# Turning row maxima without a negation, two-step head sums on GpSimd, and a context split shared in halves

## The chip, the cores and the metric

The kernel runs on one core of a Trainium2 chip. The metric is the device time of one execution in microseconds. Three executions of the kernel before took 1130.72, 1132.65 and 1134.04 us; the median is 1132.65 us.

## The reference, cut to what matters

```python
x = x + xattn(layernorm(x), ctx, ctx, wq, bq, wk, bk, wv, bv, wo, bo)
x = x + ffn(layernorm(x), w_gate, w_up, w_down)

# xattn: x is 8 x 224 x 512, ctx is 8 x 750 x 512, 16 heads of 32
qh, kh, vh = proj(q, wq, bq), proj(k, wk, bk), proj(v, wv, bv)
scores = einsum('bhqd,bhkd->bhqk', qh, kh) / sqrt(32)
probs = softmax(scores, axis=-1)
concat = einsum('bhqk,bhkd->bhqd', probs, vh).transpose(0, 2, 1, 3).reshape(B, S, 512)
return concat @ wo.T + bo

# ffn: blockwise FP4 quantise-dequantise of both sides of every product
h = silu(fp4_linear(x, w_gate)) * fp4_linear(x, w_up)
return fp4_linear(h, w_down)
```

Everything is float32. The kernel splits each operand of the projections into a rounded high part and a low part (value minus high part) and adds three products (high by high, high by low, low by high).

## The kernel before, in words

Three blocks run one after the other; at a block's end all engines wait for each other.

**prepare** (L185 to L429) normalises x, projects the queries of all 8 batches and stores them in HBM as `q_s`. For each batch TensorE turns the normalised x (L410) and multiplies (lines L95 to L97 of the helper `split_products`), ScalarE takes the high part of the turned x (L296) and of the queries (L330), VectorE the low parts (L363, L390). In the first four batches ScalarE and VectorE also split two 128x512 chunks each of the key and value weights (L305, L372). In the trace these weights have the name `early_w`. GpSimd first writes ones into two rows of all 16 pieces of `kstack` (L280). SyncE (SP) waits at the end until every store has landed.

**attend** (L498 to L1192) works through 8 batches of 4 units. A unit is a group g of four heads. `kstack` holds, for a unit's four heads, the keys' high part twice and their low part once, stacked on 96 partitions, and two rows of ones; `qstack` holds the queries in the same way and, against the rows of ones, the negative row maximum, again in a high and a low part. So a product of the two (L1048, `score_bank`) is the score minus its maximum, and ScalarE only takes the exponential (L858). The unit's steps:

- TensorE computes the scores of the NEXT unit once more without the rows of ones, by eight tiles (four heads by two halves of the queries), two multiplications each (L1027, `max_banks`), and VectorE takes the maximum of each tile (L920, `mx`). Three of the eight tiles are made early, at the end of the unit before: two ahead of the products with the values, one behind the sums. A tile shares its bank with the tile two before it and waits for that one's maximum.
- VectorE negates the maxima, high part (L950) and low part (L953), into `neg`; TensorE turns `neg` (L1082) into a spare corner of the bank of the odd tiles; ScalarE copies the rows out as `mrow` (L826); SP moves them into `qstack` with two DMAs (L631). The second early tile waits until ScalarE has read the corner.
- Between these, key and value pieces of later units fill TensorE's time, cut in quarters (`unit_plan`, L449, spreads them over 16 slots; the turn follows the last slot's fills). A key piece is split by ScalarE (L812) and VectorE (L961) and SP stacks it by twelve DMAs (L623).
- At the end, the products of probabilities and values (L1176) and then the softmax denominators: the six 125x224 pieces of a head's probabilities are added on another engine and the result is multiplied by ones (L1186, `side_bank<-half_sum,ones`), the four heads side by side in 32 columns each. In group 0 GpSimd makes one addition a head, from six pieces to three (L761), and TensorE multiplies three chunks. In groups 1 to 3 a head takes three additions, from six pieces to one: heads 0 to 2 on GpSimd (L769, L773, L776), head 3 on VectorE (L934, L939, L942); TensorE multiplies one chunk.
- In group 0 the next batch's context is split: ScalarE the high part in four chunks (L807), GpSimd the low part of chunks 0 to 2 (L754), VectorE of chunk 3 (L911). For batch 0 this happens at the start of attend, before the first key product.

SP is one queue in program order: a DMA behind a waiting one waits with it. With every group it loads queries, stores the attention, stores quantised weights, waits for `mrow`, and only then stacks the keys.

**feed_forward** (L1195 on) is not touched by the change.

## Time and profile before

| | us |
|---|---|
| median of three executions | 1132.65 |
| the profiled execution | 1133.28 |
| its span, first to last instruction | 1131.5 |
| prepare, from the trace | 0 to 73.4 |
| attend | 73.4 to 710.4 |
| of it batches 1 to 6, each between two like points of the trace | 75.5 each |
| feed_forward | 710.4 to 1131.5 |

TensorE is busy 92% of the span, VectorE 71%, ScalarE 46%, GpSimd 49%. The profiled execution lies 1.8 us above its span, and 0.6 us above the median. "Busy" of TensorE counts an instruction until its modelled end, and consecutive ones overlap, so small waits are best seen in the distance between starts.

### The profile page before, as it was taken

To read this page: it belongs to the slowest core of one execution; us is meant where nothing else is said; L and a number is where in the kernel's file an instruction comes from. 1 tells how busy PE (TensorE), PEld (TensorE's weight loads), DVE (VectorE), ACT (ScalarE), POOL (GpSimd) and SP (SyncE) were. 2 spreads that over 40 slices of the span, in tenths; PEclk is the share of its full clock that TensorE was granted. 3 is DMA by queue.
4 is the path that set the end of the run, shared out by engine and by line. 5 is a ranking of instruction groups with operands and counts; after the bars stand their busy time and mean duration, and the time that the engine had idled before them with its cause. 6 is when DMAs were issued, how large, how long until landed. Compare 5 with 4: busy or idle time off the path is not lost. (4 is left out here: it accounts for less than half of the span.)

```text
span 1131.5 us, 21124 instructions
## 1 busy us (share of the span) xinstructions
PE 1045.3 (92%) x7004; PEld 874.3 (77%) x7004; DVE 799.3 (71%) x1215; ACT 515.9 (46%) x964; POOL 550.6 (49%) x452
## 2 busy tenths in 40 slices
PE   5977999999999999999999998387999999999996
PEld 5876888778778787787787866276888888888885
DVE  6946688677787886877878865588666666666643
ACT  3432554654645546546455445544333333333321
POOL 4010765864756658647566567244333333333311
PEclk9988999999999999999999997599999999999998
DMA  8666265364453652634536336610212122111000
GB/s 275 194 181 148 74 180 150 81 168 112 128 159 101 175 152 76 170 112 126 162 100 175 100 96 208 218 56 29 66 57 68 64 65 73 56 56 56 28 19 28
DMA packets 93213, 128.48 MB, mean 114 GB/s; under 512 B 13680, under 2 KB 52976, under 8 KB 93168
## 3 DMA queue, kind: packets, MB, share of 16 engines
q1 hardware_dynamic: 93168, 127.90, 39.2%
q8 instruction: 26, 0.43, 0.2%
q14 instruction: 19, 0.16, 0.0%
HBM read 63.53 MB, written 27.23 MB: 80 GB/s over the span
## 5 line engine op out<-in xcount | busy, mean ns | idle before, releaser
L920 DVE TENSOR_REDUCE mx<-max_banks 112x1 f32<-112x752 f32 x256 | 231.3, 933 | 77.4 <-PE max_banks L1027 77.0
L858 ACT ACTIVATE probs<-score_bank 125x448 f32<-125x448 f32 x384 | 202.9, 541 | 95.9 <-PE score_bank L1048 92.2
L1027 PE MATMUL max_banks<-kstack,qstack 96*112 96x376 f32 x512 | 137.5, 360 | 20.4 <-DVE mx L920 10.8
L1048 PE MATMUL score_bank<-qstack,kstack 98*125 98x224 f32 x768 | 152.3, 287 | 3.0 <-DMA qstack<-mrow 1.4
L1048 PEld LDWEIGHTS score_bank<-qstack,kstack 98*125 98x125 f32 x768 | 131.9, 191 | 22.5 <-ACT probs L858 7.0
L95 PE MATMUL gu_banks<-w_hi,yT_hi 128*128 128x512 f32 (+1 forms) x336 | 126.2, 376 | 2.5 <-DVE raw_buf L1525 2.5
L97 PE MATMUL gu_banks<-w_hi,yT_lo 128*128 128x512 f32 (+1 forms) x336 | 124.7, 371 | 0.0
L769 POOL TENSOR_TENSOR half_sum<-probs 125x448 f32<-125x448 f32 x72 | 83.7, 1162 | 77.3 <-ACT probs L858 77.3
L1027 PEld LDWEIGHTS max_banks<-kstack,qstack 96*112 96x112 f32 x512 | 77.8, 180 | 51.9 <-DVE mx L920 24.4
L147 POOL TENSOR_TENSOR code_h<-raw_buf,ninv_h 128x1408 f32<-128x1408 f32 x14 | 37.8, 2698 | 127.2 <-DVE ninv_h L139 127.2
L95 PE MATMUL side_bank<-ctx_hi,early_w 128*128 128x376 f32 (+1 forms) x256 | 88.4, 345 | 6.9 <-POOL ctx_lo L754 6.8
L773 POOL TENSOR_TENSOR half_sum<-half_sum,probs 125x448 f32<-125x448 f32 x72 | 89.0, 1236 | 6.8
L96 PE MATMUL gu_banks<-early_w,yT_hi 128*128 128x512 f32 x224 | 87.3, 390 | 0.0
L96 PE MATMUL side_bank<-ctx_lo,early_w 128*128 128x376 f32 (+1 forms) x256 | 86.7, 339 | 0.0
L97 PE MATMUL side_bank<-ctx_hi,early_w 128*128 128x376 f32 (+1 forms) x256 | 86.6, 338 | 0.0
L147 POOL TENSOR_TENSOR code_w<-wt,ninv_w 128x512 f32<-128x512 f32 x33 | 35.0, 1061 | 101.5 <-DVE ninv_w L139 101.5
L1176 PE MATMUL side_bank<-probs,v_sb 125*32 125x224 f32 x1536 | 81.0, 360 | 0.1
L172 POOL TENSOR_TENSOR wt<-code_w,scale_w 128x512 f32<-128x512 f32 x33 | 35.0, 1062 | 89.0 <-DVE code_w L164 89.0
L95 PE MATMUL side_bank<-early_w,ctx_hi 128*125 128x512 f32 x192 | 76.2, 397 | 0.0
L97 PE MATMUL side_bank<-early_w,ctx_lo 128*125 128x512 f32 x192 | 75.7, 395 | 0.0
L96 PE MATMUL side_bank<-early_w,ctx_hi 128*125 128x512 f32 x192 | 75.7, 394 | 0.0
L95 PEld LDWEIGHTS gu_banks<-w_hi,yT_hi 128*128 128x128 f32 x336 | 63.2, 188 | 11.9 <-DVE raw_buf L1525 3.1
(135 smaller groups left out, 2396.7 us busy)
## 6 DMA issues: line engine op xcount, KB each, us to landing
kstack<-kT_hi SPq DMA_DIRECT2D x256, 93.8 KB, 2.2
raw_buf<-ctxT SPq DMA_DIRECT2D x8, 1500.0 KB, 7.0
kstack<-kT_lo SPq DMA_DIRECT2D x128, 93.8 KB, 2.2
qstack<-q_s SPq DMA_DIRECT2D x96, 112.0 KB, 2.3
w_s<-w_T SPq DMA_DIRECT2D x33, 256.0 KB, 2.2
wt<-w_items SPq DMA_DIRECT2D x8, 1024.0 KB, 5.6
early_w<-w_s SPq DMA_DIRECT2D x4, 1024.0 KB, 7.8
late_lo<-w_s SPq DMA_DIRECT2D x5, 768.0 KB, 7.2
```

The lines of the kernel that those rows point to most:

```text
L95: nc.tensor.matmul(out, w_hi, m_hi, start=start and first, stop=False)
L96: nc.tensor.matmul(out, w_hi, m_lo, start=False, stop=False)
L97: ins = nc.tensor.matmul(out, w_lo, m_hi, start=False, stop=stop and last)
L147: self.nc.gpsimd.tensor_tensor(by_block(self.code[:, 0:width]), by_block(src), self.wide(self.ninv, slot, width // BLK), ALU.mult).then_in ...
L172: self.nc.gpsimd.tensor_tensor(by_block(dst[:, c0:c0 + w]), by_block(self.code[:, c0:c0 + w]), scale.to_broadcast((P, w // BLK, BLK)), ALU ...
L769: nc.gpsimd.tensor_tensor(two, probs[:, h, 0:2 * SQ], probs[:, h, 2 * SQ:4 * SQ], ALU.add).then_inc(pool_added, 1)
L773: nc.gpsimd.tensor_tensor(two, two, probs[:, h, 4 * SQ:6 * SQ], ALU.add).then_inc(pool_added, 1)
L858: nc.scalar.activation(probs[:, h, 2 * cp * SQ:2 * (cp + 1) * SQ], score_banks[(HALF * h + cp) % 2][0:CH, 0:2 * SQ], ACT.Exp, scale=SCORE_ ...
L920: nc.vector.reduce_max(mx[:, 2 * h + t:2 * h + t + 1], max_banks[0:QT, t, :, 0:KH], AX.XY).then_inc(max_ready, 1)
L1027: last = nc.tensor.matmul(max_banks[0:QT, t, s, 0:KH], qstack[0:96, g, h, t * QT:(t + 1) * QT], kstack[0:96, g, h, k0:k0 + KH], start=True ...
L1048: last = nc.tensor.matmul(score_banks[(HALF * h + cp) % 2][0:CH, k * SQ:(k + 1) * SQ], kstack[0:STACK, g, h, c * CH:(c + 1) * CH], qstack[ ...
L1176: nc.tensor.matmul(side_banks[bank][h * DK:(h + 1) * DK, 0:SQ], v_sb[:, c, g * P + h * DK:g * P + (h + 1) * DK], probs[:, h, c * SQ:(c + 1 ...
```

## The change

What it does, part by part:

1. *Maxima.* TensorE turns `mx` itself, 8 columns in place of 16. ScalarE writes `row_hi` with scale -1, VectorE writes `row_lo` from the bank and `row_hi` (`row_rest`), and only then are the rows ready. The two negations are gone. The turn now stands in front of the last slot's fills.
2. *Sums.* In groups 1 to 3 GpSimd sums all four heads, by two additions each, and leaves two chunks; TensorE multiplies two chunks by ones. VectorE's three additions are gone.
3. *Context.* VectorE splits chunks 0 and 1, then GpSimd chunks 2 and 3 (it waits for VectorE's two). For batch 0 all of it moves into prepare, behind batch 6 of the queries. For this `kstack` is cut into an early and a late half, the late one made in attend.
4. *Prepare.* The low parts of the key and value weights move from VectorE to GpSimd; GpSimd writes 8 pieces of ones instead of 16 there, and the other 8 in attend; the waits for the stores' landing move to the first users in attend.
5. *SP.* In group 0 the key stack goes ahead of the maxima's rows.

```diff
@@ prepare @@
-            for g in range(G):
+            for g in range(G // 2):
                 for h in range(HG):
                     wait(pool, stack_ready, g * HG + h)
-                    pool.memset(kstack[96:STACK, g, h, :].bitcast(F32), 1.0).then_inc(stack_ready, 1)
+                    pool.memset(early_kstack[96:STACK, g, h, :].bitcast(F32), 1.0).then_inc(stack_ready, 1)
...
+            for n in range(KC + 2):
+                weights_lo(n)
             quant.ratios(pool, 0, 0, wt[:, :], 512)
+            for n in range(KC + 2, 2 * KC):
+                weights_lo(n)
             quant.values(pool, 0, 0, wt[:, :], 512)
+            for c in range(2, KC):
+                pool.wait_ge(ctx_hi_ready, c + 1)
+                nc.gpsimd.tensor_tensor(ctx_lo[:, c, :], ctx_raw[:, c, :], ctx_hi[:, c, :].bitcast(F32),
+                                        ALU.subtract).then_inc(ctx_lo_ready, 1)
...
+                if b == B - 2:
+                    act.wait_ge(first_ctx_loaded, 16)
+                    for c in range(KC):
+                        nc.scalar.activation(ctx_hi[:, c, :], ctx_raw[:, c, :], ACT.Copy
+                                             ).then_inc(ctx_hi_ready, 1)
...
-                if b < 4:
-                    weights_lo(b)
...
-            sp.wait_ge(item_stored, 16)
-            sp.wait_ge(first_ctx_loaded, 16)
-            sp.wait_ge(q_stored[0], 32 * (B // 2))
-            sp.wait_ge(q_stored[1], 32 * (B // 2 - 1) + 32 * G)
@@ unit_plan @@
         if op[0] in ("max", "scores"):
+            if next_unit and slot == slots - 1:
+                plan.append(main[end])
             plan += fills[slot * len(fills) // slots:(slot + 1) * len(fills) // slots]
@@ attend, SP @@
             load_items(0)
+            sp.wait_ge(q_stored[0], 32 * (B // 2))
+            sp.wait_ge(q_stored[1], 32 * (B // 2 - 1) + 32 * G)
...
+                    if with_k and g == 0:
+                        sp.wait_ge(k_split, v[g]["k"])
+                        stack_k(gg)
                     if not (last and g == G - 1):
                         sp.wait_ge(mrow_ready, v[g]["m"])
                         stack_m((g + 1) % G)
-                    if with_k:
+                    if with_k and g > 0:
@@ attend, GpSimd @@
+                pool.wait_ge(ctx_lo_dve, b * 2 + 2)
+                for c in range(2, KC):
...
                 nc.gpsimd.tensor_tensor(two, two, probs[:, h, 4 * SQ:6 * SQ], ALU.add
-                                        ).then_inc(pool_added, 1)
-                pool.wait_ge(pool_added, n + 2)
-                nc.gpsimd.tensor_tensor(half_sum[:, h, 0:SQ], half_sum[:, h, 0:SQ],
-                                        half_sum[:, h, SQ:2 * SQ], ALU.add).then_inc(sums_ready, 1)
+                                        ).then_inc(sums_ready, 1)
...
-                    for h in range(POOL_HEADS[g]):
-                        full_sums(b, g, h)
+                    for h in range(HG):
+                        pair_sums(b, g, h)
@@ attend, ScalarE and VectorE @@
-                nc.scalar.activation(mrow[:, :], max_turned, ACT.Copy).then_inc(mrow_ready, 1)
+                nc.scalar.activation(row_hi[:, :], max_turned, ACT.Copy, scale=-1.0).then_inc(row_hi_ready, 1)
...
+            def row_rest(V):
+                dve.wait_ge(row_hi_ready, V + 1)
+                nc.vector.scalar_tensor_tensor(out=row_lo[:, :], in0=max_turned, scalar=-1.0,
+                                               in1=row_hi[:, :].bitcast(F32), op0=ALU.mult,
+                                               op1=ALU.subtract).then_inc(mrow_ready, 1)
...
                     if has_early(g, last):
-                        early_maxima(b * G + (g + 2), range(EARLY))
+                        early_maxima(b * G + (g + 2), range(EARLY_FIRST))
                     if g == 0 and not last:
-                        split_ctx_end(b + 1)
+                        split_ctx(b + 1)
+                    if has_early(g, last):
+                        early_maxima(b * G + (g + 2), range(EARLY_FIRST, EARLY))
@@ attend, TensorE @@
-                nc.tensor.transpose(max_turned, neg[:, :], identity[0:QT, 0:QT]
+                nc.tensor.transpose(max_turned, mx[:, :], identity[0:QT, 0:QT]
...
-                    chunks = 1 if g > 0 else HALF
+                    chunks = SUM_CHUNKS[g]        # (3, 2, 2, 2)
```

TensorE at the end of group 1 of batch 0, before. `L97 side_bank<-ctx_hi,early_w` ends a quarter of a key piece, L1082 is the turn, L1048 a pair of scores, L1027 the maximum's tiles, L1176 the products with the values, L1186 the sums:

```order
L1048 MATMUL score_bank<-qstack,kstack 125x224 x2
L95 MATMUL side_bank<-ctx_hi,early_w 128x374
L96 MATMUL side_bank<-ctx_lo,early_w 128x374
L97 MATMUL side_bank<-ctx_hi,early_w 128x374
L1082 MATMUL max_banks<-identity,neg 16x112
L1048 MATMUL score_bank<-qstack,kstack 125x224 x2
L1027 MATMUL max_banks<-kstack,qstack 112x376 x4
L1176 MATMUL side_bank<-probs,v_sb 32x224 x24
L1186 MATMUL side_bank<-half_sum,ones 32x224 x4
L1027 MATMUL max_banks<-kstack,qstack 112x376 x4
```

The same place of the changed kernel:

```order
L1024 MATMUL score_bank<-qstack,early_kstack 125x224 x2
L1054 MATMUL max_banks<-identity,mx 8x112
L95 MATMUL side_bank<-ctx_hi,early_w 128x374
L96 MATMUL side_bank<-ctx_lo,early_w 128x374
L97 MATMUL side_bank<-ctx_hi,early_w 128x374
L1024 MATMUL score_bank<-qstack,early_kstack 125x224 x2
L1003 MATMUL max_banks<-late_kstack,qstack 112x376 x4
L1150 MATMUL side_bank<-probs,v_sb 32x224 x24
L1158 MATMUL side_bank<-half_sum,ones 32x224 x8
L1003 MATMUL max_banks<-late_kstack,qstack 112x376 x4
```

The turn has moved up by three multiplications, and the sums are eight instead of four (the trace counts each of these float32 multiplications twice).

VectorE from the last maximum of group 1 of batch 0 to the early maxima, before; `REGISTER_ALU` and `ISA` rows are register work:

```order
L920 TENSOR_REDUCE mx<-max_banks 112x1
L950 TENSOR_TENSOR neg<-zeros,mx 112x8
L953 SCALAR_TENSOR_TENSOR neg<-mx,neg 112x8
L933 ISA
L934 TENSOR_TENSOR half_sum<-probs 125x448
L959 REGISTER_ALU
L961 SCALAR_TENSOR_TENSOR kT_lo<-side_bank,bk_sb,kT_hi 128x374
L937 REGISTER_ALU
L938 ISA
L939 TENSOR_TENSOR half_sum<-half_sum,probs 125x448
L941 REGISTER_ALU
L942 TENSOR_TENSOR half_sum<-half_sum 125x224
```

The same stretch of the changed kernel:

```order
L923 TENSOR_REDUCE mx<-max_banks 112x1
L933 SCALAR_TENSOR_TENSOR row_lo<-max_banks,row_hi 8x112
L939 REGISTER_ALU
L941 SCALAR_TENSOR_TENSOR kT_lo<-side_bank,bk_sb,kT_hi 128x374
L922 ISA
L923 TENSOR_REDUCE mx<-max_banks 112x1
```

Between the last maximum of a unit and the first early one of the next, five operations besides the key's low part have become one.

GpSimd in prepare, before and changed:

```order
L280 MEMSET kstack 2x750 x16
L147 TENSOR_TENSOR code_w<-wt,ninv_w 128x512
L172 TENSOR_TENSOR wt<-code_w,scale_w 128x512
L192 UNCONDITIONAL_BRANCH
```

```order
L275 MEMSET early_kstack 2x750 x8
L281 TENSOR_TENSOR early_w<-wraw_kv,early_w 128x512 x6
L147 TENSOR_TENSOR code_w<-wt,ninv_w 128x512
L281 TENSOR_TENSOR early_w<-wraw_kv,early_w 128x512 x2
L172 TENSOR_TENSOR wt<-code_w,scale_w 128x512
L292 TENSOR_TENSOR ctx_lo<-raw_buf,ctx_hi 128x750 x2
```

Eight weight subtractions and two chunks of the context have come in, eight fills of ones have gone.

## Rows read from the trace of the kernel before

**Rows 1.** The page: TensorE's busy us, share; a group of GpSimd with its mean ns.

```profile
PE 1045.3 (92%) x7004; PEld 874.3 (77%) x7004; DVE 799.3 (71%) x1215; ACT 515.9 (46%) x964; POOL 550.6 (49%) x452
...
L147 POOL TENSOR_TENSOR code_w<-wt,ninv_w 128x512 f32<-128x512 f32 x33 | 35.0, 1061 | 101.5 <-DVE ninv_w L139 101.5
```

**Rows 2.** Stretches: length, PE, PEld, DVE, ACT, POOL busy (count), TensorE clock, DMA.

```profile
70.00:76.40 6.40, 0.00 (x0) 0.01 (x1) 1.77 (x2) 3.07 (x5) 2.64 (x6) 0.84 0.51 151
76.40:107.00 30.60, 23.56 (x103) 20.69 (x104) 18.01 (x26) 4.99 (x9) 2.31 (x1) 0.83 0.65 157
...
358.00:434.00 76.00, 73.60 (x593) 60.30 (x591) 59.01 (x83) 41.78 (x82) 49.05 (x42) 1.00 0.48 133
```

**Rows 3.** TensorE's waits, 130 to 700 us: us in total, times, longest.

```profile
PE max_banks L1027 <- DVE mx L920: 8.0, 30, 0.5
...
PE max_banks L1082 <- DVE neg L953: 2.2, 7, 0.5
...
PE score_bank L1048 <- DMA qstack<-mrow: 1.4, 2, 0.7
```

**Rows 4.** TensorE's timeline, batch 3: start, us, what, [idle before <-releaser].

```profile
362.70 1.32 PE L1186 MATMUL side_bank<-half_sum,ones 125*32 125x224 f32 x24
...
374.32 1.24 PE L1027 MATMUL max_banks<-kstack,qstack 96*112 96x376 f32 x4
...
378.13 0.59 PE L1186 MATMUL side_bank<-half_sum,ones 125*32 125x224 f32 x8 [0.17 <-DVE half_sum L942]
...
379.82 0.60 PE L1027 MATMUL max_banks<-kstack,qstack 96*112 96x376 f32 x2 [0.25 <-DVE mx L920]
...
389.70 0.26 PE L1082 MATMUL max_banks<-identity,neg 112*16 112x112 f32 x1 [0.29 <-DVE neg L953]
...
393.34 0.56 PE L1186 MATMUL side_bank<-half_sum,ones 125*32 125x224 f32 x8
393.83 0.97 PE L1027 MATMUL max_banks<-kstack,qstack 96*112 96x376 f32 x4
```

**Rows 5.** Timelines of GpSimd and VectorE, batch 3.

```profile
361.94 6.09 POOL L754 TENSOR_TENSOR ctx_lo<-raw_buf,ctx_hi 128x750 fp32r<-128x750 f32 x3
...
364.59 0.94 DVE L920 TENSOR_REDUCE mx<-max_banks 112x1 f32<-112x752 f32 x1 [2.63 <-PE max_banks L1027]
...
375.40 1.41 POOL L773 TENSOR_TENSOR half_sum<-half_sum,probs 125x448 f32<-125x448 f32 x1
...
382.30 1.15 POOL L769 TENSOR_TENSOR half_sum<-probs 125x448 f32<-125x448 f32 x1 [4.48 <-ACT probs L858]
383.53 1.16 POOL L773 TENSOR_TENSOR half_sum<-half_sum,probs 125x448 f32<-125x448 f32 x1
```

**Rows 6.** Timelines of GpSimd and VectorE in prepare.

```profile
1.71 12.70 POOL L280 MEMSET kstack<- 2x750 f32 x16
...
7.87 1.99 DVE L355 TENSOR_SCALAR xn<-xt,mv,rstd 112x512 f32<-112x512 f32 x2
...
15.37 1.00 DVE L355 TENSOR_SCALAR xn<-xt,mv,rstd 112x512 f32<-112x512 f32 x2
```

**Rows 7.** TensorE's waits from 20 to 70 us.

```profile
PE t_bank L410 <- DVE xT_lo L363: 2.6, 4, 1.7
```

**Rows 8.** VectorE's groups to 70 us: busy us, mean ns, idle before.

```profile
L372 DVE TENSOR_TENSOR early_w<-wraw,early_w 128x512 fp32r<-128x512 f32 x8 | 5.1, 682 | 0.1
```

**Rows 9.** Timelines of SP, ScalarE and TensorE where prepare ends.

```profile
71.12 0.46 SPq L263 DMA_DIRECT2D q_s<-qst_lo  x1
...
73.43 2.98 ACT L807 ACTIVATE ctx_hi<-raw_buf 128x750 fp32r<-128x750 f32 x4 [3.33 <-PEq L192]
...
74.29 4.37 SPq L616 DMA_DIRECT2D qstack<-q_s  x9
...
76.42 0.65 PE L95 MATMUL side_bank<-ctx_hi,early_w 128*128 128x376 f32 x1 [6.80 <-POOL ctx_lo L754]
...
84.47 1.29 SPq L623 DMA_DIRECT2D kstack<-kT_hi  x2
```

## What the change should do to the time

> **What bounds the kernel.** I read the page first, then the busy time by stretches, TensorE's waits, and the timelines of single batches, engine beside engine. The page shows TensorE busy 92% of the span [rows 1]; no other engine comes near. By stretches there are two kinds of time that the change touches. In a middle batch TensorE is busy 73.6 of 76.0 us at full clock [rows 2]: what is left there is small, and the reader is to see that each extra multiplication is paid in full. Around the seam between prepare and attend it is idle: nothing at all runs on it from 70 to 76.4 us, and up to 107 us it is busy 23.6 of 30.6 us at a mean granted clock of 0.83, the two levels of 1.2 and 2.4 GHz mixed [rows 2]. The largest gain for the least work must lie there.
>
> In the batches TensorE waits mainly for the maxima (8.0 us, 30 times), for the negated ones (2.2 us, 7 times), twice for the DMA of the maxima's rows [rows 3]. These totals understate: a wait of 0.26 us idle costs also what overlaps elsewhere. So I take costs from start distances [rows 4].
>
> **The sums: more for TensorE.** Eight counted multiplications by ones take 0.59 us from first start to last end, twenty-four 1.32 us [rows 4]. Eight more cost (1.32 - 0.59) / 2 = 0.37 us. They come in 3 units of 8 batches: 24 x 0.37 = 8.8 us, on the bound engine and hidden by nothing.
>
> **The waits that go, in one middle batch.** With VectorE's three additions and two negations gone, the early maxima no longer stand behind a sum.
> - From the start of the sums to the end of the next four tile multiplications group 1's end takes 378.13 to 379.82 + 0.60 = 380.42, 2.29 us, because of two waits for `mx`, the later of 0.25 us idle; group 2's end, 393.34 to 393.83 + 0.97 = 394.80, 1.46 us [rows 4]. Difference 0.83 us, at the ends of groups 1 and 3 (the second is alike). After group 1 some 0.2 us comes back, since the third tile's maximum is then what the (2,0) tile waits for. 1.66 - 0.2, and a little overlap, is 1.3 us.
> - The wait for the negated maxima in group 2: 389.70 carries 0.29 us idle [rows 4], and about 0.45 us by start distance. The last maximum there ends some 0.8 us ahead of the turn's new place. Gone: 0.45 us.
> - The second early tile waits for the corner: four tile multiplications take 1.24 us at 374.32, 0.97 us without it [rows 4]. The turn now stands a quarter of a piece (some 0.5 us) earlier, but the rows are read twice, by ScalarE behind its exponential, then by VectorE. I take all of it, 0.27 us, in groups 1 and 3: 0.5 us, with 0 and 0.6 as bounds.
> - Waits for the sums: 0.17 us idle at 378.13, 0.35 by distance [rows 4]. GpSimd now does four heads. A head is 382.30 to 383.53 + 1.16, 2.39 us, with the step to the next 2.45 us [rows 5], so 9.8 us for four. In group 1 it begins when the context is done. Before, that was 361.94 + 6.09 = 368.0 us [rows 5]. Now it must wait for VectorE's two chunks (to about 363.7, an estimate) and does two of 6.09 / 3 = 2.03 us: 367.8. The sums end at 377.6 us, and TensorE, 0.3 us early, asks for them at about 377.5. So the wait stays at 0.2 to 0.3 us, and group 3 may keep 0.1. I book nothing saved.
>
> Together 1.3 + 0.45 + 0.5 = 2.25 us saved, 3 x 0.37 = 1.1 us added: 1.15 us less a batch, 6.9 us over six. Batch 0 has the same kinds of waits, somewhat smaller: 0.9 us. In the last batch ScalarE's exponentials set the pace in the late units: 0.2 us. The two waits for `qstack<-mrow` [rows 3] cost about 0.85 us each by start distance; one of them may go: 0.8 us. Batches: 8.8 us less. Bounds: 3 us (corner and sum waits stay, new ones of 0.2 us a unit) and 13 us.
>
> The context split costs nothing more: VectorE's two chunks fall between its second and third early maxima, where it sits idle 2.63 us [rows 5]; even at GpSimd's 2.03 us each, 4.1 us, they would run over by 1.5 us, and that is the price of a batch if the cover is gone. I go by the nearer price, about 1 us each: hidden. SP's key stack ahead of the rows in group 0 is hidden too: the key pieces are split long before the turn. The queue behind it (queries, attention, weights) only moves forward.
>
> **Prepare.**
> - First x. VectorE's first two normalisations took 1.99 us while GpSimd was filling ones (1.71 to 14.41 us); the next pair took 1.00 us [rows 6]. Half the fills end near 8.1 us. The chain to TensorE's first product (normalise, weight split, low part of x) shortens by 0.8 us (bounds 0 and 1.0).
> - VectorE loses eight weight splits, 5.1 us [rows 8], and TensorE's waits for it in these batches are 2.6 us [rows 7]. That is the most that can come; I take 2.3 us.
> - The seam. The last store is issued at 71.12, attend starts at 73.43, the context's high part takes 2.98 us, TensorE starts at 76.42 [rows 9]. Now the context is split while TensorE still multiplies. Its high part is ahead of the copy of the quantised item, for which SP's store and the eight stores behind it wait: SP's last issue slips from 71.12 + 0.46 by some 1.1 us to about 72.7 us, and VectorE's two chunks end about there. TensorE can then start at 73.0 us instead of 76.42: 3.4 us (bounds 2.0 and 4.2, the seam's own 0.3 us and a slip of nothing or of twice as much).
> - Key pieces. One more wait for a context chunk, about 0.5 us, goes, and the granted clock stood at 0.84 and 0.83 in the two stretches [rows 2], the lower level for some 7 us right behind the gap. With a gap of 3 us instead of 6.8 us it may or may not fall again. I take 0.9 us in all (bounds -1 and 2.5).
> - Behind that SP's issues make the chain: the query loads, 4.37 us from 74.29, then the key stack, from 84.47 [rows 9]. The loads now wait for the stores' landing (about 2 us after the last issue), so they end near 75.5 us if prepare itself were no shorter, before or with the keys. The whole chain moves forward; nothing else comes in.
>
> Prepare and seam: 0.8 + 2.3 + 3.4 + 0.9 = 7.4 us less, bounds 3 and 11. feed_forward doesn't change.
>
> Here the Trainium skill speaks against the change. The row first: the pair of normalisations took 1.99 instead of 1.00 us beside GpSimd's fills [rows 6]. By the Trainium skill (SBUF — State Buffer, "Who interferes with whom") VectorE and GpSimd share a port pair as an exclusive lock, and a `tensor_scalar` of VectorE can need it, so the second to come waits for the whole operation of the first. By that rule the weight splits put on GpSimd would block VectorE's normalisations; this is the second rival below.
>
> **Sum.** 7.4 + 8.8 = 16.2 us from the profiled execution's 1133.3 us: 1117 us. The profiled execution lies 0.6 us above the median, too little to correct.
>
> **The rivals.**
> 1. *The seam gives less* (chance 0.14): the clock falls again, SP's stores hold the block's end, so that of 7.4 us only 2 remain. For it: the half clock in both places before 107 us [rows 2]. Against: one 3.4 us piece of the gap is ScalarE's context work alone [rows 9]. Time: 1133.3 - 8.8 - 2 = 1122.5 us.
> 2. *The port* (0.10): each of the eight splits on GpSimd, 1.06 us like its other 128x512 operations [rows 1], holds a normalisation of VectorE for its whole length: 8.5 us instead of the 5.1 us that VectorE is rid of. TensorE then waits 3.4 us more instead of 2.3 us less, 5.7 us against the forecast. Against it: the splits follow ScalarE's weights, when VectorE begins with the statistics, so that a split and a normalisation overlap in part only. Time: 1123 us.
> 3. *The batches give nothing* (0.14): the 8.8 us of ones are paid and the waits for the maxima's corner and the sums take the place of those removed; only the seam's 7.4 us stay. Time: 1133.3 - 7.4 = 1126 us.
> 4. *GpSimd becomes the bound* (0.04): the fourth head's sum, last on GpSimd in 24 units, comes late. It decides from 16.2 / 24 = 0.68 us a unit. With the contended addition of this trace (1.41 us, against 1.16) [rows 5] in all eight places, the last ends 8 x 0.25 = 2 us later, less 1 us of slack in groups 2 and 3: 1.0 us x 24 = 24 us. Time: 1141 us, slower. Against: the contention came from VectorE's own additions, which go.
> 5. *More than the sum* (0.10): full clock through the seam, both row waits gone: 1110 us.
>
> **Numbers.** The forecast, 1117 us, has 0.48; its own range is 1112 to 1121 us. To hold 8 in 10 the range takes in rivals 1 and 2 and part of 3 and 5: 1109 to 1126 us. This measurement can tell about 0.3% (3.4 us) from no change. Faster takes all of the forecast, of 1, 2, 5 and most of 3, which is 6 us faster than before: 0.93. Within 0.3%: 0.03. Slower: 0.04, rival 4 alone.
>
> **What would show it.** Right: attend's first SP instruction near 69 to 70 us; TensorE's first key product within 0.3 us of it; no wait for `xT_lo` in prepare above 0.5 us; a middle batch of 74.4 us instead of 75.5; no `mx` wait behind the sums of groups 1 and 3; sixteen counted multiplications by ones in 0.95 us. Wrong: a wait for `half_sum` above 0.4 us in most units, a wait for `row_lo` in front of the second early tile, or a middle batch at 75.5 us or more.

## The result and the profile after

The changed kernel takes 1116.6 us, the median of four executions (1116.16 to 1121.21). The kernel before, run beside it, takes 1131.87 us. The ratio is 0.9865, 95% interval 0.9844 to 0.9886: 15 us, 1.35%, faster. The forecast was 1117 us. The profiled execution took 1116.99 us with a span of 1115.2 us, 16.3 us less than the span before.

The page after: busy us and share of each engine, then GpSimd's two additions, with their mean ns (against [rows 1]):

```profile
PE 1041.7 (93%) x7196; PEld 882.0 (79%) x7196; DVE 711.7 (64%) x1110; ACT 515.0 (46%) x964; POOL 535.9 (48%) x428
...
L780 POOL TENSOR_TENSOR half_sum<-probs 125x448 f32<-125x448 f32 x96 | 110.1, 1147 | 85.6 <-ACT probs L869 84.9
...
L784 POOL TENSOR_TENSOR half_sum<-half_sum,probs 125x448 f32<-125x448 f32 x96 | 110.2, 1148 | 9.1
```

TensorE has 192 counted matmuls more, the ones, yet its busy time is not larger. VectorE lost 88 us of work. GpSimd's additions all take 1.15 us; the 1.41 us of [rows 5] is gone.

The busy time by stretches, in the columns of [rows 2]; the third is batch 3:

```profile
70.00:76.40 6.40, 5.67 (x24) 5.67 (x25) 0.61 (x1) 0.57 (x1) 5.54 (x9) 0.73 0.84 239
76.40:107.00 30.60, 23.73 (x112) 20.75 (x111) 18.69 (x28) 7.51 (x13) 2.58 (x3) 0.89 0.68 166
346.00:420.30 74.30, 72.66 (x611) 60.90 (x610) 48.33 (x70) 41.59 (x82) 45.36 (x39) 1.00 0.49 136
```

From 70 to 76.4 us, where nothing ran before, TensorE now multiplies at a granted clock of 0.73. A middle batch has 1.6 us of idle time left, before 2.4.

TensorE's waits from 130 to 700 us, in the columns of [rows 3]:

```profile
PE max_banks L1003 <- ACT v_sb L893: 5.1, 7, 0.8
PE score_bank L1024 <- DMA qstack<-row_lo: 2.9, 5, 0.8
PE side_bank L1158 <- POOL half_sum L784: 2.1, 2, 1.1
PE max_banks L1003 <- DVE mx L923: 2.0, 3, 1.1
```

The 30 waits for maxima (8.0 us) are 3 (2.0 us, all in the last batch), and the 7 for negated maxima are none. The wait for the rows' DMA is not gone: 1.4 us in two before, 2.9 us in five here.

Between like points of the two traces (first products with the values of a batch are the points inside attend) the time went here:

| stretch | before | after | difference | forecast |
|---|---|---|---|---|
| start to first key product | 76.42 | 70.73 | -5.7 | -6.5 |
| to the products of batch 0 | 56.78 | 56.08 | -0.7 | -0.9 |
| batch 0 | 75.4 | 74.0 | -1.4 | -0.9 |
| batches 1 to 6 | 6 x 75.73 | 6 x 74.30 | -8.6 | -7.7 |
| last batch, to the first output product | 49.81 | 50.00 | +0.2 | -0.2 |
| the rest | 418.71 | 418.65 | -0.1 | 0 |

(The forecast's -7.7 is its 6.9 us and the 0.8 us of row waits.) The sum is 16.3 us against 16.2. The last batch's +0.2 us can't be read as an effect of the change. With the same instructions in attend as in the changed kernel this stretch took 48.90 us in e5 (below), at a mean granted clock of 0.95, and 51.59 us in e10, at 0.83. Here it was 0.89, and before the change 0.83.

TensorE at the end of group 1 of batch 3 after the change, in the columns of [rows 4]:

```profile
362.32 0.26 PE L1054 MATMUL max_banks<-identity,mx 112*8 112x112 f32 x1
...
363.17 0.98 PE L1003 MATMUL max_banks<-late_kstack,qstack 96*112 96x376 f32 x4
364.08 2.48 PE L1150 MATMUL side_bank<-probs,v_sb 125*32 125x224 f32 x48
366.37 0.94 PE L1158 MATMUL side_bank<-half_sum,ones 125*32 125x224 f32 x16
367.24 0.93 PE L1003 MATMUL max_banks<-late_kstack,qstack 96*112 96x376 f32 x4
```

No row has a bracket: no wait for the corner (0.98 us where [rows 4] has 1.24), none for the sums, none for a maximum behind them. Sums and the next four tiles take 366.37 to 368.17, 1.8 us with 16 ones, where they took 2.29 us with 8.

### The profile page after: what moved, and what is told of

Same layout as the page of the kernel before. It is cut to its first block and busy times, and to the rows that moved or that the text cites. A ratio compares the mean times of both kernels' runs of the same rounds, so it can differ in the third digit from the quotient of the medians.

```text
span 1115.2 us, 21230 instructions
## 1 busy us (share of the span) xinstructions
PE 1041.7 (93%) x7196; PEld 882.0 (79%) x7196; DVE 711.7 (64%) x1110; ACT 515.0 (46%) x964; POOL 535.9 (48%) x428
## 5 line engine op out<-in xcount | busy, mean ns | idle before, releaser
L780 POOL TENSOR_TENSOR half_sum<-probs 125x448 f32<-125x448 f32 x96 | 110.1, 1147 | 85.6 <-ACT probs L869 84.9
L97 PE MATMUL gu_banks<-w_hi,yT_lo 128*128 128x512 f32 (+1 forms) x336 | 124.7, 371 | 0.0
L784 POOL TENSOR_TENSOR half_sum<-half_sum,probs 125x448 f32<-125x448 f32 x96 | 110.2, 1148 | 9.1
L97 PE MATMUL side_bank<-ctx_hi,early_w 128*128 128x376 f32 (+1 forms) x256 | 86.8, 339 | 0.0
L1024 PE MATMUL score_bank<-qstack,late_kstack 98*125 98x224 f32 x384 | 76.1, 293 | 4.1 <-DMA qstack<-row_lo 2.9
L1024 PEld LDWEIGHTS score_bank<-qstack,early_kstack 98*125 98x125 f32 x384 | 68.5, 187 | 9.8 <-ACT probs L869 1.0
L97 PE MATMUL side_bank<-early_w,ctx_lo 128*125 128x512 f32 x192 | 75.5, 393 | 0.0
L96 PE MATMUL side_bank<-early_w,ctx_hi 128*125 128x512 f32 x192 | 75.5, 393 | 0.0
L1024 PEld LDWEIGHTS score_bank<-qstack,late_kstack 98*125 98x125 f32 x384 | 64.4, 193 | 13.9 <-ACT probs L869 5.9
L1024 PE MATMUL score_bank<-qstack,early_kstack 98*125 98x224 f32 x384 | 73.7, 276 | 0.2 <-ACT probs L869 0.2
L1003 PE MATMUL max_banks<-late_kstack,qstack 96*112 96x376 f32 x256 | 64.7, 352 | 8.0 <-ACT v_sb L893 5.6
L172 POOL TENSOR_TENSOR wt<-code_w,scale_w 128x512 f32<-128x512 f32 x33 | 35.0, 1061 | 75.4 <-DVE code_w L164 75.4
```

Source lines behind the costliest of these rows:

```text
L96: nc.tensor.matmul(out, w_hi, m_lo, start=False, stop=False)
L97: ins = nc.tensor.matmul(out, w_lo, m_hi, start=False, stop=stop and last)
L172: self.nc.gpsimd.tensor_tensor(by_block(dst[:, c0:c0 + w]), by_block(self.code[:, c0:c0 + w]), scale.to_broadcast((P, w // BLK, BLK)), ALU ...
L780: nc.gpsimd.tensor_tensor(two, probs[:, h, 0:2 * SQ], probs[:, h, 2 * SQ:4 * SQ], ALU.add).then_inc(pool_added, 1)
L784: nc.gpsimd.tensor_tensor(two, two, probs[:, h, 4 * SQ:6 * SQ], ALU.add).then_inc(sums_ready, 1)
L1003: last = nc.tensor.matmul(max_banks[0:QT, t, s, 0:KH], qstack[0:96, g, h, t * QT:(t + 1) * QT], kstack(g)[0:96, h, k0:k0 + KH], start=True ...
```

## The experiments

A median stands beside the 1116.6 us of the changed kernel, which was not run again in these series; ratios are to the kernel before, run in the same series. One warning first, which the traces gave: kernels that are alike up to attend have their first key product anywhere from 69.4 to 73.1 us. The granted clock varies too. Of six executions of e7, the two with a mean of 0.977 took 1111.8 and 1114.0 us, and the two with 0.969 took 1118.7 and 1120.0 us. It was 1.00 in batches 1 to 6 of every profiled execution but e4's, and varied at the seam (0.86 to 0.94) and in the last batch. So medians of single kernels tell nothing below some 1.5 us (an estimate), and I read small differences between like points of the traces. A batch in batches 1 to 6 took 73.9 to 74.3 us in the five kernels whose batches were not meant to differ or hardly do (after, e5, e6, e7, e10).

| run | median us | ratio, 95% interval | first key product | batch, 1 to 6 |
|---|---|---|---|---|
| e1 turn back | 1132.8 | 0.9999, 0.9988 to 1.0010 | 70.6 | 76.6 |
| e2 sums as before | 1128.5 | 0.9952, 0.9938 to 0.9967 | 70.3 | 75.5 |
| e3 negation back | 1123.6 | 0.9914, 0.9896 to 0.9931 | 73.1 | 74.7 |
| e4 three additions on GpSimd | 1180.7 | 1.0406, 1.0383 to 1.0428 | 69.8 | 82.0 |
| e5 weight splits on VectorE | 1117.7 | 0.9864, 0.9842 to 0.9886 | 72.3 | 74.1 |
| e6 context split back in attend | 1121.3 | 0.9901, 0.9881 to 0.9920 | 70.5 | 74.2 |
| e7 row_hi sent first | 1117.3 | 0.9853, 0.9827 to 0.9880 | 72.7 | 74.0 |
| e8 turn earlier still | 1117.5 | 0.9853, 0.9830 to 0.9876 | 69.4 | 73.7 |
| e9 value wait later | 1109.9 | 0.9796, 0.9769 to 0.9822 | 70.0 | 73.5 |
| e10 seam moves | 1117.2 | 0.9875, 0.9858 to 0.9892 | 69.9 | 73.9 |
| e11 four moves together | 1105.0 | 0.9751, 0.9732 to 0.9770 | 69.6 | 72.8 |
| e12 six moves | 1105.2 | 0.9748, 0.9729 to 0.9767 | 68.7 | 73.1 |

### e1: the turn behind the last fills again

```diff
-            if next_unit and slot == slots - 1:
-                plan.append(main[end])
...
-    return plan + main[end + 1 if next_unit else end:], pieces
+    return plan + main[end:], pieces
```

> The changed kernel with the turn of the maxima again behind the last slot's fills. The row rests on the turn's place because two engines now read the corner one after the other. Theory A: in the changed kernel's trace VectorE's reading of the corner ends 0.06 us before the second early tile in groups 1 to 3 (the tile loses 0.03 us); with the turn 0.53 us later the tile waits 0.5 us in each of them and 0.5 us in group 0, some 2.0 us a batch, so about 1116.6 + 15 = 1131 us, with a new wait for row_lo in front of the early tiles and a middle batch of 76.3 us. Rival B: as in the prediction, the move is worth only the corner wait of the kernel before, 0.27 us in two units a batch, and a little of the wait for the rows' DMA: 1116.6 + 5 = 1121 us, a middle batch of 74.9 us.

The whole gain is gone: 1132.8 us. The timelines of TensorE and VectorE in e1 at the same place (group 1, batch 3), then TensorE's total of these waits:

```profile
369.81 0.26 PE L1052 MATMUL max_banks<-identity,mx 112*8 112x112 f32 x1
...
371.45 0.60 PE L1001 MATMUL max_banks<-late_kstack,qstack 96*112 96x376 f32 x2 [0.81 <-DVE row_lo L931]
...
370.62 0.61 DVE L939 SCALAR_TENSOR_TENSOR kT_lo<-side_bank,bk_sb,kT_hi 128x374 fp32r<-128x374 f32 x1 [2.22 <-ACT kT_hi L825]
371.14 0.25 DVE L931 SCALAR_TENSOR_TENSOR row_lo<-max_banks,row_hi 8x112 fp32r<-8x112 f32 x1
```

```profile
PE max_banks L1001 <- DVE row_lo L931: 17.3, 22, 0.8
```

Counted from the turn's start, the corner is free after 1.6 us (the key piece that ends the fills is now split ahead of the row), and the second early tile could start after 0.8 us, so it waits 0.8 us. There are 22 such waits. Theory A holds (76.6 us a batch where it said 76.3). With the turn late, these waits are 17.3 us, more than all the waits for maxima and negated maxima before the change (8.0 and 2.2 us, [rows 3]). So the reading by two engines in series needs the early turn; the two edits can't be priced apart.

### e2: the sums as before

```diff
-        SUM_CHUNKS = (HALF, 2, 2, 2)
+        SUM_CHUNKS = (HALF, 1, 1, 1)        # three additions: heads 0 to 2 GpSimd, head 3 VectorE
```

> The changed kernel with the sums of groups 1 to 3 as before: three additions a head, head 3 on VectorE, one chunk multiplied by ones. Theory A (the prediction's terms): 24 chunks of ones less, 8.8 us saved; the waits for maxima behind the sums come back, 1.3 us a batch, and in group 1 a sums wait of 0.35 us: 8 x 1.65 = 13 us lost, so 1116.6 - 8.8 + 13 = about 1121 us, middle batch 74.9 us, with mx waits behind the sums of groups 1 and 3. Rival B: with the negations gone VectorE has room for one head's sums, the waits stay small, and the ones were 8.8 us for nothing: 1108 to 1110 us, middle batch 73.3 us.

1128.5 us: A's sign, at more than double its price, 12 us instead of 4.4 (10 us by the ratios). But A's mechanism did not come. The wait is another one, in TensorE's waits and in VectorE's timeline, group 2:

```profile
PE max_banks L1037 <- DVE row_lo L963: 13.1, 22, 1.0
```

```profile
384.21 0.63 DVE L949 TENSOR_TENSOR half_sum<-probs 125x448 f32<-125x448 f32 x1 [1.65 <-ACT probs L881]
384.75 0.26 DVE L963 SCALAR_TENSOR_TENSOR row_lo<-max_banks,row_hi 8x112 fp32r<-8x112 f32 x1
```

VectorE's addition stands ahead of `row_lo`, and the corner is late again. The waits that A named stayed away: in batches 0 to 6 the sums and the next four tiles take 1.55 us in groups 1 to 3, against 1.81 us in the changed kernel, with no wait for a maximum, and the sums start 0.17 us behind the last product, as there. On these two points rival B was right, and that A's sign came out is luck. So what the 8.8 us of ones are shown to buy is that no sum stands ahead of the row. Whether the maxima would wait for the sums if the row did not come late, e2 can't tell, since TensorE's wait for the corner gives VectorE up to 1.0 us more in a unit.

### e3: the negation back

```diff
-                nc.scalar.activation(row_hi[:, :], max_turned, ACT.Copy, scale=-1.0)
+                nc.scalar.activation(mrow[:, :], max_turned, ACT.Copy)
...
-                nc.tensor.transpose(max_turned, mx[:, :],
+                nc.tensor.transpose(max_turned, neg[:, :],      # negated by two operations of VectorE
```

> The changed kernel with the maxima negated by VectorE's two operations before the turn (16 columns turned, one row copy by ScalarE), everything else as changed. Theory A (the prediction): the wait for the negated maxima comes back, 0.45 us in one to four units a batch, 1 to 2 us a batch at most: 1120 to 1125 us. Rival B: in the changed kernel the last maximum ends 0.9 us ahead of the turn, and VectorE is no longer held by sums, so the negations fit nearly; the rows are ready 0.3 us earlier, which shortens the wait for their DMA in front of group 3's scores (0.8 to 1.0 us by start distance in five batches): 1115 to 1117 us, middle batch 74.0 to 74.4 us.

1123.6 us by the median, inside A's range; the profiled execution's span is 9.4 us longer than the changed kernel's, of which 2.4 lie in prepare (variation), 0.8 in batch 0, 2.3 in batches 1 to 6 and 3.5 in the last batch. So a middle batch costs 0.4 us more, where A said 1 to 2. Of the last batch's 3.5 us, 2.2 are two waits for the negated maxima; the rest can't be told from the granted clock, 0.81 there against 0.89. Rival B is right on the rows (no wait for their DMA in batches 1 to 6) and wrong on the negations. TensorE's total of the waits for them, then GpSimd, VectorE and TensorE of e3 in group 1 of batch 3:

```profile
PE max_banks L1064 <- DVE neg L942: 7.2, 22, 1.5
```

```profile
365.43 1.15 POOL L784 TENSOR_TENSOR half_sum<-probs 125x448 f32<-125x448 f32 x1 [0.41 <-ACT probs L873]
...
365.61 0.99 DVE L939 TENSOR_TENSOR neg<-zeros,mx 112x8 fp32r<-112x8 f32 x1
366.64 0.17 DVE L942 SCALAR_TENSOR_TENSOR neg<-mx,neg 112x8 f32<-112x8 f32 x1
...
366.86 0.26 PE L1064 MATMUL max_banks<-identity,neg 112*16 112x112 f32 x1 [0.24 <-DVE neg L942]
```

The first negation takes 0.99 us, the second, of the same 112x8 values, 0.17. The first began inside GpSimd's addition and ended 0.02 us after that addition's end (365.43 + 1.15 = 366.58). More of this in the section on the hardware.

### e4: the third addition on GpSimd too

```diff
+                pool.wait_ge(pool_added, n + 2)
+                nc.gpsimd.tensor_tensor(half_sum[:, h, 0:SQ], half_sum[:, h, 0:SQ],
+                                        half_sum[:, h, SQ:2 * SQ], ALU.add).then_inc(sums_ready, 1)
```

> The changed kernel with GpSimd making the third addition as well, for all four heads of groups 1 to 3, and one chunk multiplied by ones instead of two. Theory A: 24 x 0.37 = 8.8 us of ones go, but the last head's sum ends later by its own third addition and that of the head before, 1.2 to 1.3 us with their semaphores, of which 0.36 us is slack: a wait for half_sum of 0.9 us in 24 units, 21 us; together 1116.6 + 12 = about 1129 us. Rival B: GpSimd has room (it is idle some 4 us a unit), the wait stays below 0.3 us: 1108 to 1111 us.

```profile
PE side_bank L1161 <- POOL half_sum L787: 43.3, 21, 2.5
```

```profile
L787 POOL TENSOR_TENSOR half_sum<-half_sum 125x224 f32<-125x224 f32 x76 | 50.5, 665 | 6.0
```

1180.7 us, far beyond both. A counted the third additions of the last two heads less the slack, 0.9 us a unit. The wait is 1.9 to 2.5 us in most units (the first row is of TensorE's waits, the second of GpSimd's groups): each of the four third additions (0.67 us and its semaphore) pushes the next head, and GpSimd doesn't catch up with ScalarE's heads. The clock has a part in it as well: from 130 to 640 us, where the other kernels have a granted clock of 1.00, it is 0.96 here. This is what the prediction's fourth rival looks like when it comes true; in the changed kernel itself GpSimd stands one addition a head away from it.

### e5: the weight splits on VectorE

```diff
+                if b < 4:
+                    weights_lo(b)        # VectorE, not GpSimd
```

> The changed kernel with the low parts of the key and value weights split by VectorE again, as before the change, inside the first four batches of prepare. Theory A: the 5.1 us of splits stand in VectorE's chain there and TensorE waits for xT_lo again; the changed kernel's last query product comes about 2.9 us earlier than before the change, of which 1.0 us is the first normalisation, so 1.9 us come back: 1118.5 us, first key product at 72.6 us instead of 70.7. Rival B: in the changed kernel the load of x ends the wait of batch 3 (2.3 us idle on VectorE) and GpSimd's splits stretch two small operations of VectorE by 0.6 us each, so that the move was worth little: 1116 to 1117 us, first key product at 70.2 to 71.2 us.

1117.7 us, no difference that the median can tell. In the traces, from the statistics of batch 3 of x to the last query product: 44.3 us before, 42.2 after, 44.9 in e5. So the move saves 2.7 us there (1.1 us against the slowest of the other kernels with the splits on GpSimd, 43.8 us in e3 and e7); but the faster VectorE then meets another limit. VectorE in prepare of the changed kernel:

```profile
7.93 1.00 DVE L370 TENSOR_SCALAR xn<-xt,mv,rstd 112x512 f32<-112x512 f32 x2
...
24.30 1.29 DVE L360 BATCH_NORM_STATS2 st<-xt 112x6 f32<-112x512 f32 x2 [2.30 <-DMA xt<-x]
...
36.19 0.80 DVE L134 TENSOR_SCALAR scale_w<-bmax_w 128x32 f32<-128x32 f32 x1
...
37.41 0.83 DVE L139 TENSOR_SCALAR ninv_w<-inv_w 128x32 f32<-128x32 f32 x1
```

It waits 2.3 us for the load of x, which in e5 cost 0.3. That load's landing (22.8 to 24.8 us in the kernels with the splits on GpSimd) is the first source of prepare's variation. The last two rows took 0.18 us each before; beside GpSimd's splits (35.67 to 38.20 us) they take 0.8.

### e6: the first context split back in attend

```diff
+            split_ctx(0)        # ScalarE, VectorE, GpSimd at attend's start; none in prepare
```

> The changed kernel with the first context split at the start of attend again (ScalarE, VectorE and GpSimd as in the loop), the rest as changed. Theory A (the prediction's 3.4 us for the seam): 1120 us, first key product 3.4 us later, at 74.1 us. Rival B: with the split out of prepare ScalarE's copy of the quantised item and SP's last stores come some 1.2 us earlier, and so does the block's end, and the 0.9 us in which TensorE waits for constants lie beside the split: net 1.0 to 1.5 us later, first key product near 72 us, 1117.6 to 1118.5 us.

1121.3 us, and a surprise on where it lies. From the start of the last query product to the start of the first key product it is 7.1 us before, 4.3 after, and 4.5 in e6: moving the split is worth 0.2 us of this gap. In the kernels that have the changed kernel's seam it is 4.3 to 4.4 us. The 1.85 us more come behind, up to batch 0's products, with further waits for context chunks and a granted clock of 0.89 against 0.91; but that stretch varies from 55.4 to 57.5 us in kernels with the changed kernel's seam, and is 57.9 in e6.

SP's first DMA in attend stands 4.1 us behind the last query product before, 3.4 after, 2.5 in e6. From the end of SP's last store issue to that DMA it is 1.8 us before and 0.4 to 0.5 us after and in e6: the block ends sooner because SP no longer waits in it for its stores. The changed kernel gives 0.9 us of that back, since its stores go out later (their last issue ends 3.0 us behind the last query product, 2.1 in e6). From SP's first DMA to the first key product it is 3.0 us before, 0.9 after and 2.0 in e6. No run moved the wait for the stores alone. And TensorE, seam of the changed kernel and of e6:

```profile
70.73 0.44 PE L95 MATMUL side_bank<-ctx_hi,early_w 128*128 128x376 f32 x1 [4.01 <-POOL identity L181]
```

```profile
70.48 0.65 PE L95 MATMUL side_bank<-ctx_hi,early_w 128*128 128x376 f32 x1 [4.21 <-DVE ctx_lo L909]
```

In e6 the first key product waits for a chunk split by VectorE (0.93 us), where before it was GpSimd's (1.77 us), and VectorE's two chunks take 1.79 us and not the 4.43 us they took before beside GpSimd's two. By like points the split's place is worth 2.05 us. But the profiled execution, 1118.35 us, is the fastest of six. The median lies 3.6 to 4.0 us above those of e5, e7 and e8 in the same series, near A's 3.4 us. So the size is open between 2 and 4 us; what is shown is that little of it lies in the gap, where A had it.

### e7, e8: the wait for the rows' DMA

```diff
+                    sp.wait_ge((row_hi_ready, mrow_ready)[r], (hi_count, lo_count)[r])   # e7
...
-            if next_unit and slot == slots - 1:
+            if next_unit and slot == slots - 2:                                         # e8
```

> The changed kernel with SP waiting for each of the two rows apart, so that the DMA of row_hi is issued when ScalarE has written it and not when VectorE has written row_lo, 0.3 us later. Theory A: the wait for the rows' DMA in front of group 3's scores (2.9 us in five times) is the serial chain turn, row_hi, row_lo, two issues of 0.7 us one behind the other, landing: each wait becomes 0.3 us shorter, 1.5 us in all: 1115 us, group 3's period 14.3 us in place of 14.6 in those batches. Rival B: how long the DMA takes to land varies by more than that and decides alone: no change, 1116 to 1117 us.

> The changed kernel with the turn one slot earlier still, behind the pair of scores before. Theory A: the rows are on their way some 0.8 us sooner, the DMA wait in front of group 3's scores (0.8 to 1.0 us by start distance in five batches) goes, and no maximum is missing, since the last one ended 0.9 us ahead of the turn: 1116.6 - 4.5 = 1112 us, middle batch 73.7 us. Rival B: the turn's slack is shorter than the slot, TensorE waits at the turn for the last maximum for 0.2 us or more in each of 28 units, 6 us, and the gain is given back: 1116 to 1119 us, with a wait for mx at the turn.

Medians: 1117.3 and 1117.5 us, neither apart from the changed kernel. In e7 one wait of 0.83 us is left in batches 1 to 6 and none other above 0.13, against four of 0.5 to 0.8. But with the changed kernel's instructions in attend these waits add up to 2.8 us in its own trace, 2.0 in e6, 1.5 in e5 and 0.8 in e10, and the batch of 74.0 us lies inside the spread of the three, so e7 stays open. e8 keeps 0.2 to 0.6 us a batch: A's direction, but the rows' waits are not gone:

```profile
PE score_bank L1024 <- DMA qstack<-row_lo: 1.2, 3, 0.6
PE side_bank L1158 <- POOL half_sum L784: 0.2, 1, 0.2
```

The rows have 0.6 us more time in e8, and waits of up to 0.6 us remain, so the chain from the turn to the issue is not all. All these waits, here and in the changed kernel, stand in front of the scores of group 3. SP at that place of the changed kernel, batch 3:

```profile
376.90 0.41 SPq L641 DMA_DIRECT2D wt<-w_items  x1
377.94 0.72 SPq L638 DMA_DIRECT2D qstack<-row_hi  x1
378.71 0.64 SPq L638 DMA_DIRECT2D qstack<-row_lo  x1
```

Group 2's scores come as long after their turn (5.69 us against 5.70) and never wait. What differs is the load of 1024 KB (6.0 us to landing) issued 1.04 us ahead of the rows' 3.5 KB; before the change it was 1.99 us ahead. Batch 0 of the changed kernel, with 1.82 us, doesn't wait; nor does e3 in batches 1 to 6, with 1.33 us and rows issued 0.6 us sooner behind the turn. That the rows queue behind the load fits all of this, but the kernel before waited 0.7 us once with 2.01 us, and no run moved the load: argued, not shown.

### e9 to e12: towards a faster kernel

```diff
-                    wait(pe, *left[bank])
-                    if g == 0:
-                        pe.wait_ge(v_ready, b * NCH + NCH)
...
                     if has_early(g, last):
                         for n in range(EARLY_FIRST):
                             early(n)
+                    wait(pe, *left[bank])
+                    if g == 0:
+                        pe.wait_ge(v_ready, b * NCH + NCH)
```

> The changed kernel with TensorE's two waits at the end of group 0 (for the last value piece, and for the bank that the products take) moved from in front of the two early tiles to behind them, right ahead of the products that need them. Theory A: the wait for v_sb (5.1 us in 7 times, 0.91 us each by start distance) is covered by the two tiles, 0.95 us long: 7 or 8 times 0.85 us less, 6 to 7 us: 1110 us, middle batch 73.45 us. Rival B: row_lo is read only at 347.7 us of the shown batch, since VectorE makes codes before it; the second tile then waits for the corner instead, and half of the gain or more is given back: 1113 to 1116 us.

1109.9 us; group 0's unit takes 29.8 us instead of 30.7 and a batch 73.5 instead of 74.3. Theory A. The wait for `v_sb`, the largest that the changed kernel had left, is gone from TensorE's list. One batch, with a wait of 1.7 us for the rows' DMA, took 76.2 us; the other five took 72.9 to 73.2 us.

e10 moves three things at the seam:

```diff
-                if b == B - 2:                      # ScalarE: the context, then the item's copy
+                if b == B - 1:                      # now the item's copy, then the context
...
+                if b == B - 1:                      # VectorE: its two chunks ahead of the query parts
...
-            pe.wait_ge(const_ready, 3)              # now behind the first keys' pieces
```

> The changed kernel with three things moved at the seam: ScalarE copies the quantised item before it splits the first context, VectorE splits its two chunks before the last batch's query low parts, and TensorE waits for attend's constants only ahead of the first maximum's tiles. Theory A: SP's last stores and the block's end come 0.9 us earlier behind the last query product (2.5 us as in the run without the split in prepare, instead of 3.4), and the 0.9 us of constants no longer stand in front of the first key product: the gap from the last query product to the first key product is 2.6 us instead of 4.3, 1115 us. Rival B: the loads of the queries and the stacking of keys behind the seam set the time, not TensorE's first product, so that the start of batch 0's products with the values moves by under 0.5 us: 1116 to 1117 us.

The gap is 3.5 us, 0.75 us less, all from the constants; attend still starts 3.5 us behind the last query product. Eight query stores of 0.5 us each go out one behind the other from 65.65 us, since ScalarE's three microseconds of context stand ahead of the query parts wherever they are put whole. Median 1117.2 us: nothing that the times can tell.

> The changed kernel with four moves together: the turn one slot earlier, row_hi sent as soon as it is written, the value wait behind the early tiles, and the seam's three. Theory A: they add up: turn 0.6 us and value wait 0.85 us in seven batches, 10 us, and 1.7 us at the seam: about 1105 us, middle batch 72.9 us. Rival B: GpSimd's sums, already asked for 0.25 us too early in group 3 with the earlier turn, become the bound as TensorE gets faster: 1108 to 1110 us, middle batch 73.4 us, waits for half_sum in groups 1 and 3.

e11 has e7, e8, e9 and e10 together: 1105.0 us, and the batch is 72.8 us. Theory A by the total and by the batches; its 1.7 us at the seam are only 0.75 us of gap, so that the total meets it to the tenth is partly luck.

> The kernel of the four moves with two more: ScalarE splits the first context chunk by chunk between the query groups of batch 6, and VectorE its two chunks between those of batch 7, so that no query store waits behind them; and in groups 1 and 2 of the last batch GpSimd makes one addition a head and TensorE multiplies three chunks by ones. Theory A: the gap from the last query product to the first key product shrinks from 3.5 to 2.6 us; in the last batch a head's sum costs GpSimd 1.7 us instead of 2.4, the last head ends 1.8 us sooner, and of the waits for half_sum of 1.7 and 1.3 us some 2 us go after 2 x 0.37 us of ones are paid: 1105.0 - 0.9 - 2 = 1102 us. Rival B: the last batch is bound by ScalarE's exponentials and the tail behind them, so that the end of attend moves by under 0.5 us, and the seam's gain is lost in the variation of prepare (1 to 2 us between executions): 1104 to 1106 us.

```diff
+                    if b == B - 2:                  # ScalarE, behind query group g
+                        nc.scalar.activation(ctx_hi[:, g, :], ctx_raw[:, g, :], ACT.Copy)
...
-                    chunks = SUM_CHUNKS[g]
+                    chunks = HALF if last and g < G - 1 else SUM_CHUNKS[g]
```

1105.2 us. The gap falls to 2.6 us as expected. In the last batch the waits for `half_sum` are gone, and yet nothing is won in the total. TensorE's waits from 630 to 685 us, e11 and then e12:

```profile
PE side_bank L1157 <- POOL half_sum L784: 2.3, 2, 1.3
PE max_banks L1003 <- DVE mx L923: 2.0, 3, 1.1
PE score_bank L1024 <- ACT probs L869: 0.9, 3, 0.5
PE side_bank L1149 <- ACT probs L869: 0.2, 1, 0.2
```

```profile
PE max_banks L1006 <- DVE mx L926: 2.0, 3, 1.1
PE score_bank L1027 <- ACT probs L872: 1.3, 5, 0.5
```

From the first products of the last batch to its last multiplication by ones e11 takes 44.15 us and e12 45.14. The median is in rival B's range, but B's reason doesn't show: the ones cost 0.74 us more, and the waits for ScalarE's exponentials grow by 0.2 us, which together is 1.3 us less than the 2.3 us of idle time that went. What differs besides is the clock. From the products of group 1 to those of group 2, e11 takes 14.23 us at a granted clock of 1.00 and e12 14.75 us at 0.78. e10, with the changed kernel's instructions there, takes 16.39 us at 0.74, the changed kernel 13.82 us at 1.00. So the two traces don't tell whether the fewer additions win or lose; that stays open. Both kernels beat the changed one by 11.5 us and the one before by 27 us, a ratio of 0.975.

## Why the prediction was right or wrong, point by point

- **The sum** was forecast at -16.2 us and came out at -16.3, partly by luck, because misses cancelled: up to the first key product it gave 0.8 us less than forecast, in batches 0 to 6 1.4 us more.
- **Ones**: 16 counted take 0.94 to 0.97 us; 0.37 us a unit, as forecast.
- **Maxima's waits, negation, corner**: 1.3 + 0.45 + 0.5 us were booked a batch, and all three waits went. But they were booked as three independent savings. e1 and e2 show one chain: turn, ScalarE, VectorE, second early tile. Undoing the turn's place alone costs 16 us and the sums alone 12, together far more than the whole. The negation alone is about 7 us by the medians, but only 3.2 us in batches 0 to 6. The 1.3 us were booked to the sums leaving VectorE, and e2, with the sums back on it, has no wait for maxima behind them either: that cause is not shown. "A wait for `row_lo`" stood under what would show the forecast wrong; it exists (4.4 us in 21 times) in the weight loads and costs 0.03 us of start distance each.
- **Sums wait in group 1, "I book nothing saved"**: missed. It is gone (0.35 us a batch by start distance), since GpSimd's two context chunks take 1.8 us each, not 2.03 (the mean of 6.09 us held two of 1.8 us and one of 2.6 us beside VectorE's chunk), and no addition is slowed.
- **Row waits, "0.8 us, one of them may go"**: missed. In front of group 3 the rows are ready 1.17 us behind the turn instead of 0.61 and the last issue ends at 2.62 instead of 2.04; the waits rose by 1.5 us of idle time in this trace. I counted the earlier turn and not the second engine in series. Whether they are longer than before in the mean is not shown, since kernels with these instructions have 0.8 to 2.8 us of them in batches 1 to 6, against 1.4 us in the one trace before.
- **Last batch, -0.2**: it became 0.2 us longer, which tells nothing: the same instructions took 48.9 to 51.6 us in e5 and e10, at granted clocks of 0.95 and 0.83.
- **First x, -0.8**: the pair of normalisations went from 1.99 to 1.00 us, the first query product came 0.93 us sooner.
- **Weight splits, -2.3**: 2.0 us in this execution, but "no wait for `xT_lo` above 0.5 us" failed: 2.2 us in two, longest 1.2. The splits are worth 1.1 to 2.7 us (e5), the load of x takes part of it back.
- **Seam, -3.4**: the gap shrank by 2.8. The step that failed is its cause: I gave the gain to the context's move, and e6 shows 0.2 us of the gap for it. Without the move the gap would be nearly as short, by the block's end without the wait for the stores (1.4 us) and by a first chunk split by VectorE instead of GpSimd (0.93 us instead of 1.77). Behind the gap the move has a worth of its own, 2 to 4 us in all. "First key product within 0.3 us of attend's first SP instruction" failed, with 0.89: ones and the identity stand before it, which I had not counted.
- **Key pieces, -0.9**: 0.7 us; the granted clock fell again (0.73 and 0.89).
- **Rival 2, the port**: its mechanism is real and met two small operations of the quantiser (+0.6 us each), not the normalisations, which all took 1.0 us a pair.
- **Rivals 3 and 4**: neither came true in the changed kernel; e1 and e4 show how near they stood.

## What to carry to other kernels

When a step is split over two engines in series, put its start earlier by as much as the series grew, or its waits take the gain back (e1). Before a small difference in one stretch is explained by its waits, compare the granted clock there: 2.3 us of removed waits didn't show where it was 0.78 instead of 1.00 (e12). A right total is no proof of its terms: e2 lost time as its theory said, and none of it where the theory had it. The cheapest gain was a wait that stood in front of work which didn't need it (e9, 7 us for two moved waits).

## What the hardware showed

**Small VectorE operations behind a long GpSimd one.** The two negations before the change, by count, then least, median and longest ns; and `row_lo` after:

```profile
L950 DVE TENSOR_TENSOR neg<-zeros,mx x32: 157/504/1046, 99.1 to 689.7; 112x8 fp32r<-112x8 f32 x32
L953 DVE SCALAR_TENSOR_TENSOR neg<-mx,neg x32: 166/168/1065, 99.3 to 690.4; 112x8 f32<-112x8 f32 x32
```

```profile
L933 DVE SCALAR_TENSOR_TENSOR row_lo<-max_banks,row_hi x32: 252/261/264, 92.6 to 673.2; 8x112 fp32r<-8x112 f32 x32
```

The same 8 columns take 0.16 or 1.06 us. In the trace before, all 30 negations over 0.25 us ended 20 to 28 ns behind the end of a GpSimd instruction, and in e3 all 24 ended 22 to 26 ns behind one; with GpSimd idle all took 0.17 us at most. Which of the two began first decides: 15 negations before and 21 in e3 also overlapped GpSimd's work and were not held, and all of these had begun 19 to 160 ns ahead of the GpSimd instruction. (One more before the change began 75 ns ahead of the GpSimd instruction's end and took 0.17 us too.) `row_lo`, which reads one operand from the bank, never varies, though 31 of its 32 ran beside GpSimd's work. The Trainium skill (SBUF — State Buffer, "Who interferes with whom") says that a VectorE instruction with two SBUF inputs contends with a GpSimd instruction that reads SBUF, for the whole of it, and one with at most one SBUF input, outside the two-port modes, does not; the trace agrees on both sides. This is a part of what turning the maxima before the negation bought; e3 has 7.2 us of waits for the negated maxima.

**Prepare's length varies by its loads.** In the kernels that have the changed kernel's prepare (it, e1 to e4 and e7 to e9) the load of x for batch 3 let VectorE go on at 22.9 to 24.8 us, and the first key product came between 69.4 and 73.1 us.

**Chunks split side by side.** Before the change two 128x750 chunks split by VectorE beside GpSimd's two took 1.99 and 2.53 us, and GpSimd's 1.77 and 2.48. Apart, in the changed kernel, VectorE's take 0.93 us each and GpSimd's 1.8.
